# Spreading the first four heads' gate maxima with TensorE in an mLSTM stage, and starting their exponentials ahead of the last gate projection

## The chip, the cores and the metric

One core of a Trainium2 chip runs the whole program. The metric is device time in microseconds (us) of one execution, as the median of the runs. The engines are TensorE (PE, its weight loads as PEld), VectorE (DVE), ScalarE (ACT), GpSimd (POOL) and SyncE (SP), which here issues the DMAs. An instruction stands in line on its engine: whatever is behind a waiting instruction waits too.

## The reference

The program is two layers, each an attention block and a feed-forward block on `x` of 8 batches x 256 rows x 512. The change lies in the third block, an mLSTM attention with 16 heads of 32 columns. With `q` the normalised rows and `k = v` the context, and everything per head:

```
ig = x @ Wi + bi ; fg = x @ Wf + bf            # x = [q, k, v], one number per head and row
cum = cumsum(log_sigmoid(fg))
log_D[s, t] = cum[s] - cum[t] + ig[t]          # for t <= s, else -inf
D = exp(log_D - max_t log_D)
C = (qh @ kh^T) / sqrt(32) * D
h = C / (max(|sum_t C|, exp(-max log_D)) + eps) @ vh
```

followed by a norm over each head's 32 columns. The kernel writes `g = ig - cum` and `m` for the running maximum of `g`, so that `D[s, t] = exp(g[t] - m[s])` for t <= s, and the floor of the denominator is `exp(-(cum + m))`.

## The kernel before

The four blocks of the model run one after the other, each in an instruction block with a barrier behind it. Within the mLSTM block (function `mlstm`) every engine has a program written out by hand, and semaphores order them.

First comes a gate phase over the 8 batches. For batch b TensorE turns the normalised rows (`turn`), ScalarE copies them out of PSUM (`queries`), TensorE projects the gates (`gates`, 16 matmuls), ScalarE adds the bias (`gates` on ACT), and SP stores the turned queries to DRAM (`store_q`) and moves the 2 x 16 gate rows into tiles that hold 64 rows, 4 batches x 16 heads (`gate_rows`). Half n = 0 holds batches 0 to 3 and n = 1 holds batches 4 to 7. When half 0 is complete, ScalarE's `soft_log` and VectorE's `gate_scan` make `g`, the maxima, their negative `negm` and the exponent of the floors `fl`.

Then come the heads, batch by batch, in 4 groups k of 4 heads each; (b, k) names one group. For a group:

- the row of `negm` of each head must stand on all 128 partitions. SP stores `negm` to DRAM (`store_negm`) and reads it back with a DMA that repeats each row 128 times (`decays` on SP, two DMAs of 8 heads and 1 MB each per batch, into `nm`, called `h_negm` in the rows);
- VectorE adds the triangular mask (`mask`, one instruction per group, 128 x 1024);
- ScalarE takes the exponentials with `g` as the bias (`decays` on ACT, 8 instructions per group, into `h_d`);
- TensorE computes query times key (`scores`, into the PSUM tile `qk`, called `h_qk`), VectorE multiplies by the exponentials (`weigh`, two instructions per group, into `h_c`), and TensorE multiplies by the values (`values`, into `h_pv`).

The order is fixed: VectorE does `mask` (0,0) and (0,1) and then for each group `weigh` and the `mask` of two groups later; ScalarE works one group ahead of `weigh`. GpSimd finishes each batch (`finish`). The second half of the gates is scanned in the middle of batch 0 (`soft_log(1)` on ScalarE, `gate_scan(1)` on VectorE).

The names on the way to the first `weigh`: `floors` (exponential of `fl` on ScalarE), `turn_back` (TensorE turns `g` and the floors so that rows lie on partitions), `gate_columns` (VectorE copies both out of PSUM), `stage_g` and `stage_v` (ScalarE copies the batch's bias and values).

## Time and profile before

| | us |
|---|---|
| median of 3 runs | 1248.1 (1247.97 to 1249.54) |
| the profiled execution, its own time | 1251.21 |
| span of its trace | 1249.4 |
| busy in the span: TensorE, VectorE, ScalarE, GpSimd | 1105.2, 835.8, 521.6, 398.5 |

All moments below are us from the start of the span. The mLSTM block runs from about 422 to 630; its gate phase ends at about 468, and its heads follow. The granted clock of TensorE is a share of its full clock: 1.00 is 2.4 GHz and 0.50 is 1.2 GHz.

### The profile page before, as it was taken

The numbers are of one execution on the slowest core, as the hardware profiler recorded it, in microseconds if no ns is written. First come the engines' busy times: TensorE is split into PE (matmuls) and PEld (weight loads), VectorE is DVE, ScalarE is ACT, GpSimd is POOL, SyncE is SP. The second block draws the span as 40 slices with busy tenths as digits, with TensorE's granted clock in tenths as the row PEclk, the third lists the DMA queues.
The fourth block names the chain that finished last, engine by engine and source line by source line (L and its number), as shares of the span: only waits on it lengthen the run. The fifth ranks groups of instructions, "written<-read, shape, count | busy, mean of one in ns | idle before, by whom it ended". The sixth has DMA issues, their size and how long they took to land. (4 is left out here: it accounts for less than half of the span.)

```text
span 1249.4 us, 22248 instructions
## 1 busy us (share of the span) xinstructions
PE 1105.2 (88%) x6269; PEld 832.2 (67%) x6270; DVE 835.8 (67%) x1611; ACT 521.6 (42%) x1099; POOL 398.5 (32%) x322
## 2 busy tenths in 40 slices
PE   6999799878889595999848997899999999999997
PEld 5989666444444355898847774777777777777773
DVE  3448447878786545878647795767677677666646
ACT  1332134166666237888723233433333333333330
POOL 0000000111110110466734001356566555555630
PEclk9999899999999796999968999899999999999999
DMA  7324420010000166665073322678888798777659
GB/s 255 145 108 159 153 99 1 1 17 1 0 0 1 53 232 233 254 235 218 1 257 135 67 78 80 199 187 230 205 211 235 189 243 236 194 191 189 141 99 368
DMA packets 99757, 184.35 MB, mean 148 GB/s; under 512 B 13529, under 2 KB 32345, under 8 KB 99712
## 3 DMA queue, kind: packets, MB, share of 16 engines
q1 hardware_dynamic: 82080, 145.46, 34.0%
q0 software_dynamic: 17632, 38.32, 15.2%
q8 instruction: 24, 0.39, 0.1%
q14 instruction: 21, 0.17, 0.0%
HBM read 137.61 MB, written 50.34 MB: 150 GB/s over the span
## 5 line engine op out<-in xcount | busy, mean ns | idle before, releaser
L2268 POOL DMA_INDIRECT y_d<-tail,x_ox x78 | 163.7, 2099 | 133.2 <-ACT tail L2495 110.4
L2340 PE MATMUL x_h<-x_w_hi,x_t_hi 128*128 x320 | 128.0, 400 | 2.2 <-DVE x_t_lo L2509 2.2
L2341 PE MATMUL x_h<-x_w_lo,x_t_hi 128*128 x320 | 127.8, 399 | 0.0
L2342 PE MATMUL x_h<-x_w_hi,x_t_lo 128*128 x320 | 127.7, 399 | 0.0
L1549 POOL DMA_INDIRECT x_g<-r_d,x_ix x80 | 85.0, 1063 | 132.8 <-issue 115.9
L2509 DVE TENSOR_TENSOR x_w_lo<-w,x_w_hi (+1 forms) x64 | 109.5, 1751 | 2.6 <-ACT x_w_hi L2466 2.6
L210 POOL TENSOR_TENSOR ln_rstd<-ln_ve,powers 128x2 f32<-128x2 f32 (+1 forms) x40 | 26.2, 655 | 266.7 <-DVE ln_ve L204 266.7
L2457 ACT ACTIVATE x_gs<-x_h 128x256 f32<-128x256 f32 x80 | 30.7, 384 | 184.3 <-PE x_h L2342 179.7
L2509 DVE TENSOR_TENSOR x_t_lo<-x_xb,x_t_hi 128x512 fp32r<-128x512 f32 x80 | 55.2, 691 | 41.9 <-ACT x_t_hi L2452 37.8
L1460 DVE SCALAR_TENSOR_TENSOR h_c<-h_qk,h_d 128x768 f32<-128x768 f32 x64 | 58.2, 950 | 28.3 <-ACT h_d L1273 11.7
L2340 PEld LDWEIGHTS x_h<-x_w_hi,x_t_hi 128*128 128x128 f32 x320 | 60.9, 190 | 17.5 <-issue 2.6
L2359 PE MATMUL x_o<-x_w_hi,x_avt_hi 128*128 x160 | 71.7, 448 | 0.9 <-issue 0.7
L2341 PEld LDWEIGHTS x_h<-x_w_lo,x_t_hi 128*128 128x128 f32 x320 | 60.9, 190 | 14.9
L2342 PEld LDWEIGHTS x_h<-x_w_hi,x_t_lo 128*128 128x128 f32 x320 | 60.8, 190 | 14.9
L2509 DVE TENSOR_TENSOR x_avt_lo<-x_ab,x_avt_hi 128x256 fp32r<-128x256 f32 x80 | 33.5, 419 | 54.2 <-ACT x_avt_hi L2462 54.2
L1272 ACT ACTIVATE h_d<-h_negm,h_g 128x256 f32<-128x256 f32 x128 | 63.6, 497 | 10.3 <-DVE h_negm L1449 8.3
L2360 PE MATMUL x_o<-x_w_lo,x_avt_hi 128*128 x160 | 63.3, 396 | 0.0
L577 PE MATMUL p_bank<-wo,z_t 128*128 128x512 f32 x128 | 56.4, 594 | 2.6 <-DVE z_t L633 2.6
L488 PE MATMUL ring<-xt,wg 128*128 128x256 f32 x256 | 56.6, 379 | 0.0
L1383 PE MATMUL h_pv<-h_v,h_c 128*128 128x99 f32 x256 | 54.7, 297 | 0.0
L838 PE MATMUL turn_a<-w2t,f_hqt 128*128 128x512 bf16 x176 | 42.1, 389 | 12.8 <-ACT f_hqt L897 12.8
L597 ACT ACTIVATE z_t<-y_bank,gn_beta,gn_gamma 128x128 f32<-128x128 f32 x64 | 23.2, 474 | 70.3 <-PE y_bank L565 70.3
(427 smaller groups left out, 2693.8 us busy)
## 6 DMA issues: line engine op xcount, KB each, us to landing
w<-in_L_ffn_w SPq DMA_DIRECT2D x32, 1024.0 KB
h_negm<-negm_d SPq DMA_DIRECT2D x16, 1024.0 KB, 7.0
w<-in_L_ffn_w SPq DMA_DIRECT2D x32, 512.0 KB
raw<-in_L_ffn_w SPq DMA_DIRECT2D x3, 2816.0 KB, 17.1
x_res<-in_x SPq DMA_DIRECT2D x8, 512.0 KB, 4.9
ctx_in<-in_ctx SPq DMA_DIRECT2D x8, 512.0 KB, 3.3
kt_d<-ct SPq DMA_DIRECT2D x8, 512.0 KB, 3.0
vc_d<-ctx_in SPq DMA_DIRECT2D x8, 512.0 KB, 2.6
```

Source lines behind the costliest of these rows:

```text
L488: last = nc.tensor.matmul(ring[3 + n][:, j * S:(j + 1) * S], wg[:, k, m * P:(m + 1) * P], xt[:, k, :], start=k == 0, stop=k == KD - 1)
L577: last = nc.tensor.matmul(p_bank[c][:], zt[:, c, k * P:(k + 1) * P], wo[:, k, :], start=k == 0, stop=k == KD - 1)
L1272: nc.scalar.activation(dm[:, k % 2, j, 0:2, :], nm[:, u, h, 0:2, :], ACT.Exp, bias=gst[:, u, 0, h:h + 1])
L1460: nc.vector.scalar_tensor_tensor(cm[:, k % 2, heads], qk[:, heads, 0:3 * P], float(DH) ** -0.5, dm[:, k % 2, heads].rearrange("p j c n -> ...
L1549: nc.gpsimd.indirect_dma_start(out=xg[q][s][:], out_offset=None, in_=r_d, in_offset=bass.IndirectOffsetOnAxis(ap=ix[q][:, s:s + 1], axis=0 ...
L2268: nc.gpsimd.indirect_dma_start(out=y_d[s], out_offset=bass.IndirectOffsetOnAxis(ap=ox[q][:, s:s + 1], axis=0), in_=eo[q][s][:], in_offset= ...
L2340: nc.tensor.matmul(hbank[s], hi[:, k, :], w13p[0][:, at, k, :], start=k == 0, stop=False)
L2341: nc.tensor.matmul(hbank[s], hi[:, k, :], w13p[1][:, at, k, :], start=False, stop=False)
L2342: last = nc.tensor.matmul(hbank[s], lo[:, k, :], w13p[0][:, at, k, :], start=False, stop=k == KD - 1)
L2359: nc.tensor.matmul(obank[s], hi[:, f, :], w2p[0][:, at, f, :], start=f == 0, stop=False)
L2360: nc.tensor.matmul(obank[s], hi[:, f, :], w2p[1][:, at, f, :], start=False, stop=False)
L2509: return nc.vector.tensor_tensor(dst, src, hi.bitcast(F32), ALU.subtract)
```

## The change

Four things change, all at the passage from the gate phase to batch 0 of the heads:

1. For group (0,0) `negm` no longer comes back from DRAM. TensorE multiplies `negm` of half 0 by a column of the identity that is repeated 128 times (`spread_rows`, 4 matmuls of 256 columns), which leaves each head's row on all 128 partitions in two banks of `qk`, and VectorE copies and masks them from there (`first_mask`).
2. The floors of both halves are turned once, at the end of batch 0 (`turn_floors`, `floor_columns`, one `floors()`), and the gates of half 0 without them (`turn_gates`).
3. ScalarE stages the bias and takes the exponentials of (0,0) ahead of the gate bias of batch 7; `turn_gates(0)` and `spread_rows` stand ahead of TensorE's `gates(7)`.
4. SP issues `store_negm(0)` ahead of the loads for batch 0, and the two loads of `negm` (now heads 4 to 7 with 0.5 MB, and heads 8 to 15 with 1 MB) ahead of `gate_rows(7)`.

```diff
+    opening = qk[:, 0:HG // 2, :].rearrange("p j (h s) -> p (j h) s", s=S)
...
             if b == 5:
-                values(0, 0)
+                store_negm(0)
                 sp.wait_ge(q_stored[0], 16)
                 scores(0, 0)
+                values(0, 0)
         store_q(B - 1)
-        store_negm(0)
+        sp.wait_ge(negm_out, 16)
+        decay_rows(0, 0, HG, HF)
+        decay_rows(0, 0, HF, NH)
         gate_rows(B - 1)
-        sp.wait_ge(negm_out, 16)
-        decays(0, 0)
         values(1, 1)
...
-        def floors(n):
-            act.wait_ge(fl_in, n + 1)
-            nc.scalar.activation(fl[part(n)], fl[part(n)], ACT.Exp, scale=-1.0).then_inc(fl_ready, 1)
+        def floors():
+            act.wait_ge(fl_in, 2)
+            nc.scalar.activation(fl[:], fl[:], ACT.Exp, scale=-1.0).then_inc(fl_ready, 1)
...
+        act.wait_ge(t_sb, 1)
+        stage_g(0, 0, 0)
+        decays(0, 0, 0)
         gates(B - 1)
         act.wait_ge(fills, 1)
-        floors(0)
         stage_v(0, 0, 0)
-        act.wait_ge(t_sb, 2)
-        stage_g(0, 0, 0)
-        decays(0, 0, 0)
...
+        def turn_floors():
+            pe.wait_ge(fl_ready, 1)
+            for c in range(CB):
+                last = nc.tensor.transpose(tg[:, 1, c, :], fl[:, c * P:(c + 1) * P], ident[:])
+            last.then_inc(t_ps, 1)
+
+        def spread_rows():
+
+            pe.wait_ge(negm_ready, 1)
+            pe.wait_ge(xt_sb, 2 * B - 2)
+            r = part(0)
+            for j in range(HG):
+                last = nc.tensor.matmul(opening[:, j], ident[r, j:j + 1].to_broadcast([BH // 2, P]), negm[r, :], start=True, stop=True)
+            last.then_inc(spread, 1)
...
+        turn_gates(0)
+        spread_rows()
         gates(B - 1)
-        turn_back(0)
+        pe.wait_ge(xt_sb, 2 * B)
+        pe.wait_ge(masked, 1)
         pe.wait_ge(g_sb, B)
...
+        def floor_columns():
+            nc.vector.tensor_scalar(floor_t, tg[:, 1], M_EPS, None, ALU.add).then_inc(t_sb, 1)
...
+        def first_mask():
+
+            dve.wait_ge(spread, 1)
+            nc.vector.tensor_copy(nm[:, 0, 0:HG, 1, :], opening[:, :, P:S])
+            nc.vector.tensor_tensor(nm[:, 0, 0:HG, 0::2, :], opening.rearrange("p h (c s) -> p h c s", s=P),
+                                    future[:].unsqueeze(1).unsqueeze(1).to_broadcast([P, HG, 2, P]),
+                                    ALU.add).then_inc(masked, 1)
...
-        mask(0, 0, 0)
+        first_mask()
         mask(0, 1, 0)
```

SP's queue at the end of the gate phase, before; `d_ig` and `d_fg` are the gate rows, first of batch 5, then 6, then 7, `qt_d<-m_qt` is `store_q`, and `h_cx`, `h_qt`, `h_kt` are the values, queries and keys of batch 0:

```order
L1137 DMA d_fg<-m_gts 16x256
L1144 DMA h_cx<-vc_d 128x1024
L1154 DMA h_qt<-qt_d 128x1024 [waits m_q_stored0]
L1156 DMA h_kt<-kt_d 128x1024
L1131 DMA qt_d<-m_qt 128x1024 [waits m_xt_sb]
L1137 DMA d_ig<-m_gts 16x256 [waits m_g_sb]
L1137 DMA d_fg<-m_gts 16x256
L1131 DMA qt_d<-m_qt 128x1024 [waits m_xt_sb]
L1141 DMA negm_d<-d_negm 64x256 [waits d_negm_ready]
L1137 DMA d_ig<-m_gts 16x256 [waits m_g_sb]
L1137 DMA d_fg<-m_gts 16x256
L1149 DMA h_negm<-negm_d 128x8x256 [waits d_negm_out]
```

SP's queue at the same place, after the change:

```order
L1139 DMA d_fg<-m_gts 16x256
L1143 DMA negm_d<-d_negm 64x256 [waits d_negm_ready]
L1159 DMA h_qt<-qt_d 128x1024 [waits m_q_stored0]
L1161 DMA h_kt<-kt_d 128x1024
L1146 DMA h_cx<-vc_d 128x1024
L1133 DMA qt_d<-m_qt 128x1024 [waits m_xt_sb]
L1139 DMA d_ig<-m_gts 16x256 [waits m_g_sb]
L1139 DMA d_fg<-m_gts 16x256
L1133 DMA qt_d<-m_qt 128x1024 [waits m_xt_sb]
L1150 DMA h_negm<-negm_d 128x4x256 [waits d_negm_out]
L1150 DMA h_negm<-negm_d 128x8x256
L1139 DMA d_ig<-m_gts 16x256 [waits m_g_sb]
```

The store of `negm` has moved ahead of seven DMAs, and the loads of its rows ahead of the last gate rows.

ScalarE's program behind the gate phase, before; `m_gts` is the gate bias (batches 6 and 7), `d_fl` the floors, `h_v` `stage_v`, `h_g` `stage_g`, and `h_d` the first of the exponentials:

```order
L1242 ACTIVATE m_gts<-h_pv,m_bias 32x256 [waits m_g_ps] x2
L1254 ACT_TABLE_LOAD [waits d_fl_in]
L1254 ACTIVATE d_fl<-d_fl 64x256 [waits h_fills]
L1262 COPY h_v<-h_cx 128x2x16x32 [waits h_v_ld0]
L1258 COPY h_g<-g_t 128x32 [waits d_t_sb]
L1272 ACTIVATE h_d<-h_negm,h_g 128x256 [waits h_masked,h_g_staged]
```

And after the change, from the gate bias of batch 6 to that of batch 7:

```order
L1248 ACTIVATE m_gts<-h_pv,m_bias 32x256 [waits m_g_ps]
L1264 COPY h_g<-g_t 128x32 [waits d_t_sb]
L1278 ACT_TABLE_LOAD [waits h_masked]
L1278 ACTIVATE h_d<-h_negm,h_g 128x256 [waits h_g_staged]
L1279 ACTIVATE h_d<-h_negm,h_g 128x128
L1278 ACTIVATE h_d<-h_negm,h_g 128x256
L1279 ACTIVATE h_d<-h_negm,h_g 128x128
L1278 ACTIVATE h_d<-h_negm,h_g 128x256
L1279 ACTIVATE h_d<-h_negm,h_g 128x128
L1278 ACTIVATE h_d<-h_negm,h_g 128x256
L1279 ACTIVATE h_d<-h_negm,h_g 128x128
L1248 ACTIVATE m_gts<-h_pv,m_bias 32x256 [waits m_g_ps]
```

The exponentials have moved ahead of the last gate bias, and the table load that stands in front of them now carries the wait for the mask.

VectorE from the end of `gate_scan(0)` to the first `weigh`, before:

```order
L1436 TENSOR_TENSOR d_fl<-d_cum,d_m 64x256
L1440 COPY g_t<-d_tg 128x2x64 [waits d_t_ps]
L1441 TENSOR_SCALAR h_kept<-d_tg 128x2x64
L1449 TENSOR_TENSOR h_negm<-h_negm,h_kept 128x4x2x128 [waits h_rows_ld00] x2
L1460 SCALAR_TENSOR_TENSOR h_c<-h_qk,h_d 128x768 [waits h_qk_ps,h_d_ready]
```

And after the change:

```order
L1459 TENSOR_TENSOR d_fl<-d_cum,d_m 64x256
L1463 COPY g_t<-d_tg 128x2x64 [waits d_t_ps]
L1481 COPY h_negm<-h_qk 128x4x128 [waits h_spread]
L1482 TENSOR_TENSOR h_negm<-h_qk,future 128x4x2x128
L1474 TENSOR_TENSOR h_negm<-h_negm,h_kept 128x4x2x128 [waits h_rows_ld00]
L1493 SCALAR_TENSOR_TENSOR h_c<-h_qk,h_d 128x768 [waits h_qk_ps,h_d_ready]
```

The mask of (0,0) is now two instructions that wait for TensorE, and the mask of (0,1), which waits for the DMA, still stands ahead of the first `weigh`.

## Rows read from the trace of the kernel before

**Rows 1.** Who waited for whom from 458 to 483: total, times, longest.

```profile
ACT h_d L1272 <- DVE h_negm L1449: 8.1, 1, 8.1
DVE h_negm L1449 <- DMA h_negm<-negm_d: 7.0, 1, 7.0
```

**Rows 2.** VectorE's instructions in time: start, duration, instruction, idle time and its releaser.

```profile
460.34 0.28 DVE L1435 TENSOR_SCALAR d_negm<-d_m 64x256 f32<-64x256 f32 x1
...
478.39 2.35 DVE L1449 TENSOR_TENSOR h_negm<-h_negm,h_kept 128x1024 f32<-128x1024 f32 x2 [7.01 <-DMA h_negm<-negm_d]
482.62 1.82 DVE L1460 SCALAR_TENSOR_TENSOR h_c<-h_qk,h_d 128x768 f32<-128x768 f32 x2 [1.87 <-ACT h_d L1273]
...
492.46 1.82 DVE L1460 SCALAR_TENSOR_TENSOR h_c<-h_qk,h_d 128x768 f32<-128x768 f32 x2 [4.04 <-PE h_qk L1369]
...
498.46 1.82 DVE L1460 SCALAR_TENSOR_TENSOR h_c<-h_qk,h_d 128x768 f32<-128x768 f32 x2
```

**Rows 3.** SP's DMA issues in time, near the end of the gate phase.

```profile
462.11 0.58 SPq L1144 DMA_DIRECT2D h_cx<-vc_d  x1
...
466.18 0.64 SPq L1141 DMA_DIRECT2D negm_d<-d_negm  x1
...
473.59 1.03 SPq L1149 DMA_DIRECT2D h_negm<-negm_d  x2
```

**Rows 4.** From issue to landing, the two stores of the negated maxima (64 KB each).

```profile
DMA to landing us min/median/max: 2.0/4.7/7.4
```

**Rows 5.** From issue to landing, the 16 loads of repeated rows (1 MB each).

```profile
DMA to landing us min/median/max: 4.8/7.0/14.4
```

**Rows 6.** Single microseconds: stretch, engines' busy time, TensorE clock, DMA share, GB/s.

```profile
472.00:473.00 1.00, 0.63 (x12) 0.33 (x4) 0.00 (x0) 0.00 (x0) 0.00 (x0) 0.50 0.35 131
...
476.00:477.00 1.00, 0.00 (x0) 0.00 (x0) 0.00 (x0) 0.00 (x0) 0.00 (x0) 0.50 1.08 384
```

**Rows 7.** TensorE's matmuls in time: last gates, scores of (0,0) to (0,3).

```profile
464.59 1.91 PE L1349 MATMUL h_pv<-m_kt,m_wraw 128*32 128x256 f32 x8 [1.00 <-DMA m_kt<-kt_d]
...
470.94 1.26 PE L1368 MATMUL h_qk<-h_qt,h_kt 32*128 32x256 f32 x8
...
471.93 0.70 PE L1369 MATMUL h_qk<-h_qt,h_kt 32*128 32x128 f32 x8
...
483.63 1.67 PE L1368 MATMUL h_qk<-h_qt,h_kt 32*128 32x256 f32 x6 [11.00 <-DVE h_c L1460]
...
491.38 0.73 PE L1368 MATMUL h_qk<-h_qt,h_kt 32*128 32x256 f32 x8
...
495.11 0.73 PE L1368 MATMUL h_qk<-h_qt,h_kt 32*128 32x256 f32 x8
```

**Rows 8.** ScalarE's instructions in time: last gate bias, table load, first exponential.

```profile
468.27 0.47 ACT L1242 ACTIVATE m_gts<-h_pv,m_bias 32x256 f32<-32x256 f32 x1 [4.16 <-PE h_pv L1349]
468.75 1.28 ACT L1254 ACT_TABLE_LOAD   x1
...
479.71 0.51 ACT L1272 ACTIVATE h_d<-h_negm,h_g 128x256 f32<-128x256 f32 x1 [8.07 <-DVE h_negm L1449]
```

**Rows 9.** VectorE reading PSUM, by shape: count, busy, mean ns, idle before.

```profile
L387 DVE COPY wht<-ring 128x512 f32<-128x512 f32 x1 | 0.7, 692 | 8.4 <-PE ring L437 8.4
...
L1441 DVE TENSOR_SCALAR h_kept<-d_tg 128x128 f32<-128x128 f32 x2 | 0.6, 289 | 0.0
```

**Rows 10.** From the second scores on: columns as in rows 6.

```profile
483.60:490.50 6.90, 6.87 (x37) 6.41 (x37) 4.82 (x5) 6.58 (x17) 0.00 (x0) 0.50 0.96 344
```

**Rows 11.** GpSimd in time: the power in `finish` of batches 0, 1 and 2.

```profile
517.09 5.42 POOL L1210 TENSOR_TENSOR tail<-tail,powers 128x32 f32<-128x32 f32 x1 [9.56 <-DVE tail L1478]
...
534.62 5.42 POOL L1210 TENSOR_TENSOR tail<-tail,powers 128x32 f32<-128x32 f32 x1 [4.87 <-DVE tail L1478]
...
552.13 5.42 POOL L1210 TENSOR_TENSOR tail<-tail,powers 128x32 f32<-128x32 f32 x1 [4.60 <-DVE tail L1478]
```

**Rows 12.** Between the first two of these powers: columns as in rows 6.

```profile
521.00:537.00 16.00, 14.57 (x117) 13.42 (x115) 10.21 (x16) 11.38 (x31) 10.58 (x6) 0.79 0.53 195
```

**Rows 13.** VectorE at the barrier behind the mLSTM block.

```profile
630.69 1.29 DVE L197 BATCH_NORM_STATS2 ln_st<-x_res 128x6 f32<-128x512 f32 x2 [10.65 <-PEq L166]
```

More of the change, by code:

```diff
@@ L1095, in mlstm @@
     v_ld = [sem(f"h_v_ld{u}") for u in range(2)]
+    spread = sem("h_spread")
     (fills, dve_step, g_staged, v_staged, masked, d_ready, qk_ps, c_ready, pv_ps, h_sb, h_read, scaled,
@@ L1145, in values, with decay_rows @@
                          vc_d[ds(b, 1)].rearrange("b p n -> p (b n)")).then_inc(v_ld[u], 16)
+        def decay_rows(b, u, lo, hi):
+            sp.dma_start(nm[:, u, lo:hi, 0:2, :].rearrange("p h c s -> p h (c s)"),
+                         negm_d[ds(b * NH + lo, hi - lo), :].rearrange("(o h) s -> o h s", o=1)
+                         .partition_broadcast(P).rearrange("p o h s -> p (o h) s")).then_inc(rows_ld[u][lo // HF], 16)
         def decays(b, u):
             for f in range(2):
-                sp.dma_start(nm[:, u, HF * f:HF * (f + 1), 0:2, :].rearrange("p h c s -> p h (c s)"),
-                             negm_d[ds(b * NH + HF * f, HF), :].rearrange("(o h) s -> o h s", o=1)
-                             .partition_broadcast(P).rearrange("p o h s -> p (o h) s")).then_inc(rows_ld[u][f], 16)
+                decay_rows(b, u, HF * f, HF * (f + 1))
         def scores(b, u):
@@ L1300, in batch @@
                 if first and k == 3:
-                    floors(1)
+                    floors()
                 if k:
@@ L1310, in batch @@
             if first:
-                act.wait_ge(t_sb, 4)
+                act.wait_ge(t_sb, 3)
         queries(0)
@@ L1351, in gates, with turn_gates @@
             last.then_inc(g_ps, 1)
-        def turn_back(n):
+        def turn_gates(n):
             r = part(n)
-            for j, (src, ready) in enumerate(((g, g_ready), (fl, fl_ready))):
-                pe.wait_ge(ready, n + 1)
-                for c in range(CB):
-                    last = nc.tensor.transpose(tg[:, j, c, r], src[r, c * P:(c + 1) * P], ident[r, r])
-                last.then_inc(t_ps, 1)
+            pe.wait_ge(g_ready, n + 1)
+            for c in range(CB):
+                last = nc.tensor.transpose(tg[:, 0, c, r], g[r, c * P:(c + 1) * P], ident[r, r])
+            last.then_inc(t_ps, 1)
+        def turn_floors():
+            pe.wait_ge(fl_ready, 1)
+            for c in range(CB):
+                last = nc.tensor.transpose(tg[:, 1, c, :], fl[:, c * P:(c + 1) * P], ident[:])
+            last.then_inc(t_ps, 1)
+        def spread_rows():
[5 more added lines that the diff above has]
+            last.then_inc(spread, 1)
         def scores(b, k, u):
@@ L1396, in batch @@
             if first:
-                turn_back(1)
+                turn_gates(1)
+                turn_floors()
         pe.wait_ge(w_sum, 1)
@@ L1438, in gate_columns @@
         def gate_columns(n):
-            dve.wait_ge(t_ps, 2 * n + 2)
+            dve.wait_ge(t_ps, 2 * n + 1)
             nc.vector.tensor_copy(g_t[:, :, part(n)], tg[:, 0, :, part(n)]).then_inc(t_sb, 1)
-            nc.vector.tensor_scalar(floor_t[:, :, part(n)], tg[:, 1, :, part(n)], M_EPS, None, ALU.add).then_inc(t_sb, 1)
+        def floor_columns():
+            nc.vector.tensor_scalar(floor_t, tg[:, 1], M_EPS, None, ALU.add).then_inc(t_sb, 1)
         steps = Steps(dve, dve_step)
@@ L1496, in batch @@
                 gate_columns(1)
-                dve.wait_ge(t_sb, 4)
+                floor_columns()
+                dve.wait_ge(t_sb, 3)
         a_steps = Steps(dve, a_step)
```

## The prediction

> **What bounds the kernel now.** The change touches one passage, so I read the views in this order: who waited for whom around it, then each engine's instructions in time, the DMA landings and the traffic by single microseconds, and last what paces the batches behind it.
>
> The longest waits between 458 and 483 form one chain [rows 1]. The maxima of half 0 are ready on VectorE at 460.34 + 0.28 = 460.6, but the first mask starts at 478.39, released by the load of the repeated rows [rows 2]. Between these moments lie DMAs only: the store of `negm` is issued at 466.18, and the load that waits for it at 473.59 [rows 3], which is the store's 7.4 us to landing [rows 4]; the first load then takes 473.59 + 4.8 = 478.39 [rows 5]. Behind the masks come the exponentials, ScalarE having waited 8.07 us for the first of them [rows 8], and the first `weigh` at 482.62 [rows 2]. TensorE had finished the scores of (0,0) at 471.93 + 0.70 = 472.6 and stood for 11.00 us until `weigh` freed a bank [rows 7]. So the first `weigh` is the moment to predict, and its limit is the DMA queue.
>
> The store took 7.4 us because the queue was full: the other store of the same size took 2.0 us [rows 4]. Traffic ends at about 472.0 + 131/384 = 472.3, and at full flow the queue moves 384 GB/s of such rows [rows 6].
>
> **The new passage, step by step.** Up to 463.6 nothing differs on TensorE: `gates(6)` ends there, 1.00 us before `gates(7)` starts at 464.59, when its keys land [rows 7].
>
> TensorE: `turn_gates(0)` is two transposes, some 0.4 us as an estimate from the 8 matmuls in 1.91 us [rows 7], to 464.0. `spread_rows` is 4 matmuls of 256 columns. The nearest row is the same width and type, 8 in 1.91 us, so 4 x 0.24 = 1.0 us, and with the first weight load I take 1.2; at half clock it would be 2.0. It ends at 465.2. `gates(7)` starts then instead of 464.59 and ends 0.6 to 0.7 us later than before, at 468.9.
>
> VectorE: `first_mask` copies 128 x 512 from PSUM, 0.69 us by the one row of that shape [rows 9], and masks 128 x 1024, 2.35/2 = 1.2 us [rows 2]. It ends at 465.3 + 1.9 = 467.2.
>
> ScalarE: the table load now carries the wait for the mask, so its 1.28 us [rows 8] lies behind the wait: to 468.5. The 8 exponentials take 482.6 - 479.7 = 2.9 us, from the first of them to the `weigh` that they release [rows 2, 8]: to 471.4. Then the gate bias of batch 7, 0.47 us [rows 8], to 471.9, against 468.74 before. Only now may TensorE start the scores of (0,0); at half clock they take 470.94 to 472.6, 1.7 us [rows 7], so they end at 473.6.
>
> SP: `store_negm(0)` takes the place at 462.11, where the values of batch 0 were issued [rows 3]. It lands 2.0 us later in an empty queue and 7.4 us later at worst [rows 4]: 464.1 to 469.5. SP reaches its wait after as many issues as it had made by the end of the old store, at 466.18 + 0.64 = 466.8, and issues the loads there or at 469.5. Both moments are before 472.3, when the earlier traffic is through; since the same bytes are ahead of the loads as before, I let the queue decide. Heads 4 to 7 are 0.52 MB, 0.52/0.384 = 1.4 us, and so moved by 473.7. To this comes the time from the last byte to the release. The 1 MB load took 4.8 us, of which 2.7 moved bytes; 2.1 us are left for both ends, and I take 0.4 of them for the far end (bounds 0 and 2.1). The rows land at 474.1 (473.7 to 475.8).
>
> VectorE again: `mask` (0,1) still stands ahead of the first `weigh`, and takes 474.1 to 475.3. By then the exponentials (471.4) and the first scores (about 473) are there, so **the first `weigh` starts at 475.3 instead of 482.62, 7.3 us earlier**; the bounds of the landing give 5.6 to 7.7.
>
> **What follows.** Heads 8 to 15 need another 1.05/0.384 = 2.7 us and land at 476.8; VectorE asks for them behind the first `weigh`, which takes 1.82 us for both halves [rows 2], at 477.1. This cover is only 0.3 us thick, but a late landing first meets TensorE's slack: the third `weigh` waited 4.04 us for TensorE and not for masks [rows 2]. `gate_rows(7)` is issued at about 472 instead of 468.8 and queued behind 1.57 MB of loads; it lands at about 477.5, and ScalarE asks for it when it has done the exponentials of (0,2), at 477.1 + 1.2 + 2.9 = 481.2. If that cover were gone, each late microsecond would count. `stage_v` moves ahead of nothing that waits for it: `values` (0,0) come behind the scores of (0,1), at about 478.8. The floors of half 0 drop out here at no gain, since nothing there is on the path, and return in batch 0's end as a `floor_columns` twice as wide. The narrow one took 0.289 us; the copy of 512 took 0.692 [rows 9], so 0.40/384 x 128 = 0.13 us more, on the path at the end of batch 0.
>
> TensorE's clock is what I know least. It is at half from about 470.7 and still at half in 483.6 to 490.5, with dense work [rows 10]; at 491.38 the scores run in 0.73 us instead of 1.26 [rows 7]. If it comes back as long after the first `weigh` as before, all of batch 0 moves by 7.3.
>
> Does the gain last? The batches behind are paced by the circle of GpSimd and ScalarE. The powers in `finish` start 17.53 and 17.51 us apart [rows 11] and hardly differ, although the clock stood at 0.79 over most of the first interval [rows 12]. Nothing in them hangs on an absolute time, and the next block begins at a barrier, with VectorE idle for 10.65 us until then [rows 13]. So the sum is -7.3 + 0.1 = **-7.2 us**: the profiled execution's 1251.2 would be 1244.0, and the median, 3.1 us below that execution, 1248.1 - 7.2 = **1240.9 us**.
>
> **The rivals.**
>
> *The loads don't wait for the traffic ahead.* If they move at once, the rows land at best 4.8 us behind their issue, as the 1 MB load did [rows 5]: 466.8 + 4.8 = 471.6. The mask is done at 472.8, and the scores of (0,0), whose first half is there at about 473, decide: 9.4 us earlier, 1238.8. For it speaks only that the loads are issued 5 us before the traffic ends; against it, that the small store took 7.4 us under the same load [rows 4]. The Trainium skill, page "DMA: Bandwidth & Descriptors", section "Anatomy of one DMA — SWDGE (gpsimd) path", prices a DMA at about 2.0 us plus its bytes over 436 GB/s. By that the half load takes an estimated 3.2 us, the scores would again decide, and the time would be 1238.8. The trace agrees with that sum for the lone store (2.0 us) and not for the one under load; the same page, section "Two DMAs through the same engine are not ordered", says that the descriptors of one queue start in order, which is the forecast's side.
>
> *The clock comes back earlier.* With full clock from the second scores on, `weigh` (0,2) would wait for its exponentials alone, and `weigh` (0,3) for ScalarE, which has four short instructions (the three of `soft_log(1)` and a copy of results, 0.47 us each by the gate bias [rows 8]), two table loads and 8 exponentials to do behind 481.2: 481.2 + 1.9 + 2.6 + 2.9 = 488.6 against 498.46 [rows 2], 9.9 us earlier: 1238.3. For it speaks that TensorE's pause ahead of its dense work shrinks from 11.00 us to about 2.5; against it, that the pauses are still there.
>
> *The rows of heads 4 to 7 come late*, because the queue is shared with what follows them: landing at 478.3 as before leaves only the mask of (0,0) and its exponentials saved, `weigh` at 479.6, 3.0 us earlier: 1245.2.
>
> *The change does not do what it says.* With a landing of 14.4 us, the worst row [rows 5], the rows come at 481.2, `weigh` (0,0) at 482.4, and the time is 1248. Then the spread moved a wait from group (0,0) to (0,1).
>
> *Slower.* The half-clock stretch outlasts batch 0. Scores and values of a group take 491.38 - 483.63 = 7.75 us at half clock and 495.11 - 491.38 = 3.73 at full [rows 7], 4.0 us for each more slow group. The gain of 7.2 is eaten with the second, and with the third the kernel is 4.8 us slower: 1252.9. Over 0.2% slower begins at 2.4 such groups, about 19 us more of half clock than before; against it, the work during which the clock came back before is unchanged.
>
> **Chances.** The forecast 0.58, no waiting for traffic 0.08, an earlier clock 0.17, late rows 0.09, no effect 0.05, slower 0.03. Differences under 0.2%, 2.5 us, can't be told from none here. Faster by more: the first three and most of the late rows, 0.90; same 0.07; slower 0.03. The forecast's own range is 1239.4 to 1242.5, from the landing's bounds and about a microsecond for the profile standing for the median. The range of 8 in 10 takes in both cases of a larger gain and stops short of the late rows: 1237.4 to 1244.6.
>
> **What would show it.** In the trace of after: the spread at 464.0 to 465.2; `first_mask` ending at 467.2; a table load from 467.2, behind the wait; the loads issued near 466.8; VectorE then idle until about 474.1, released by the DMA and not by TensorE or ScalarE; `weigh` (0,0) at 475.3; the first power in `finish` at 517.1 - 7.2 = 509.9, and the next ones 17.5 us apart. The prediction is wrong if the rows land before 473 or after 476, if TensorE's clock differs over batch 0, or if the barrier at 630.7 moves by another amount than the first `weigh`.

## The result

| | median, us | runs | lowest to highest |
|---|---|---|---|
| before, timed beside it | 1249.54 | 5 | 1247.97 to 1252.17 |
| after | 1243.50 | 5 | 1241.27 to 1243.81 |

The ratio is 0.9953, with a 95% interval of 0.9937 to 0.9968: 5.9 us faster, between 4.0 and 7.9. The forecast was 7.2 us less, 1240.9 us, in a range of 1237.4 to 1244.6. The measured 1243.5 lies in that range of 8 in 10, and 1 us above the narrower one that the prediction gave its own forecast, 1239.4 to 1242.5.

The profiled execution of after took 1243.72 us with a span of 1241.9, against 1251.21 and 1249.4. Because the two traces are shifted against each other ahead of the change, I count from one moment that both have: **A**, the start of the subtraction that makes `negm` of half 0 on VectorE. A is 460.34 in before [rows 2] and 457.44 in after.

| from A, us | before | after | difference |
|---|---|---|---|
| first rows by DMA land | 18.05 | 14.71 | -3.34 |
| first `weigh` | 22.28 | 15.85 | -6.43 |
| third `weigh` | 32.12 | 25.54 | -6.58 |
| first power in `finish` | 56.75 | 50.30 | -6.45 |
| barrier behind the block | 170.35 | 163.90 | -6.45 |

So the passage gave 6.45 us, and what it gave at the first `weigh` arrived at the barrier. The span shows 7.5 because A itself came 2.9 us earlier and the rest behind the barrier ran 1.85 us longer (618.7 to 620.6). The change touches neither place. A lay between 457.4 and 460.3 in the twelve traces of this study, and the rest took 616.7 to 620.6, so I count neither as an effect. From the median beside it, 1249.54 - 6.45 = 1243.1, and 1243.5 was measured.

### The profile page after: what moved, and what is told of

The parts are those of the page before. It is cut to its first block and busy times, and to the rows that moved or that the text cites. A ratio compares the mean times of both kernels' runs of the same rounds, so it can differ in the third digit from the quotient of the medians.

```text
span 1241.9 us, 22244 instructions
## 1 busy us (share of the span) xinstructions
PE 1109.2 (89%) x6258; PEld 835.1 (67%) x6276; DVE 836.4 (67%) x1611; ACT 521.5 (42%) x1098; POOL 401.7 (32%) x322
## 5 line engine op out<-in xcount | busy, mean ns | idle before, releaser
L2302 POOL DMA_INDIRECT y_d<-tail,x_ox x78 | 166.5, 2135 | 133.9 <-ACT tail L2529 104.2
L1402 PE MATMUL h_pv<-h_v,h_c 128*128 128x99 f32 x256 | 56.0, 303 | 0.0
L1403 PE MATMUL h_pv<-h_v,h_c 128*128 128x99 f32 x256 | 53.4, 293 | 0.0
```

Of the source, the lines that this page charges most:

```text
L2302: nc.gpsimd.indirect_dma_start(out=y_d[s], out_offset=bass.IndirectOffsetOnAxis(ap=ox[q][:, s:s + 1], axis=0), in_=eo[q][s][:], in_offset= ...
```

## The profile after

VectorE in time (start, duration, instruction, idle time and its releaser), to be read against [rows 2]. Lines 1481 and 1482 are `first_mask`, 1474 is `mask`, 1493 is `weigh`, 1466 is `floor_columns`:

```profile
457.44 0.28 DVE L1458 TENSOR_SCALAR d_negm<-d_m 64x256 f32<-64x256 f32 x1
...
462.98 0.69 DVE L1481 COPY h_negm<-h_qk 128x512 f32<-128x512 f32 x1 [1.49 <-PE h_qk L1378]
463.59 1.21 DVE L1482 TENSOR_TENSOR h_negm<-h_qk,future 128x1024 f32<-128x1024 f32 x1
472.15 1.22 DVE L1474 TENSOR_TENSOR h_negm<-h_negm,h_kept 128x1024 f32<-128x1024 f32 x1 [7.35 <-DMA h_negm<-negm_d]
473.29 1.82 DVE L1493 SCALAR_TENSOR_TENSOR h_c<-h_qk,h_d 128x768 f32<-128x768 f32 x2
...
482.98 1.82 DVE L1493 SCALAR_TENSOR_TENSOR h_c<-h_qk,h_d 128x768 f32<-128x768 f32 x2 [3.71 <-PE h_qk L1388]
...
492.04 0.42 DVE L1466 TENSOR_SCALAR h_kept<-d_tg 128x256 f32<-128x256 f32 x1
...
621.34 1.29 DVE L197 BATCH_NORM_STATS2 ln_st<-x_res 128x6 f32<-128x512 f32 x2 [10.65 <-PEq L166]
```

VectorE's longest wait on the way to the first `weigh` is still one for the repeated rows, 7.35 us where it was 7.01, but only the mask of the second group hangs on it now. The exponentials of the first group no longer stand behind it: between the masks and the first `weigh` before, VectorE waited 1.87 us for them [rows 2]; here `weigh` follows at once.

TensorE (spread; scores of (0,0); the scores behind the first `weigh`) and ScalarE (table load, first exponential, last gate bias) in time, against [rows 7] and [rows 8]:

```profile
461.00 1.94 PE L1378 MATMUL h_qk<-d_negm,ident 64*128 64x256 f32 x8
...
469.65 0.74 PE L1387 MATMUL h_qk<-h_qt,h_kt 32*128 32x256 f32 x8 [3.14 <-ACT m_gts L1248]
470.16 0.45 PE L1388 MATMUL h_qk<-h_qt,h_kt 32*128 32x128 f32 x8
474.30 1.67 PE L1387 MATMUL h_qk<-h_qt,h_kt 32*128 32x256 f32 x6 [3.68 <-DVE h_c L1493]
```

```profile
464.88 1.28 ACT L1278 ACT_TABLE_LOAD   x1 [3.14 <-DVE h_negm L1482]
466.17 0.51 ACT L1278 ACTIVATE h_d<-h_negm,h_g 128x256 f32<-128x256 f32 x1
...
468.66 0.39 ACT L1279 ACTIVATE h_d<-h_negm,h_g 128x128 f32<-128x128 f32 x1
468.95 0.45 ACT L1248 ACTIVATE m_gts<-h_pv,m_bias 32x256 f32<-32x256 f32 x1
```

The table load waits 3.14 us for the mask and takes its 1.28 us behind that wait. The TensorE row of the spread says x8 where the code issues 4 matmuls.

SP's issues, and below them the time from issue to landing of the two stores of `negm`, against [rows 3] and [rows 4]:

```profile
459.21 0.59 SPq L1143 DMA_DIRECT2D negm_d<-d_negm  x1
...
463.87 2.22 SPq L1150 DMA_DIRECT2D h_negm<-negm_d  x2
469.43 0.52 SPq L1139 DMA_DIRECT2D d_ig<-m_gts  x1
```

```profile
DMA to landing us min/median/max: 2.0/2.5/3.1
```

The store of half 0 lands in 3.1 us instead of 7.4, ahead of SP's wait; the loads go out 6.43 us behind A instead of 13.25.

Windows (stretch, busy time of TensorE, its weight loads, VectorE, ScalarE and GpSimd, TensorE's granted clock, DMA share, GB/s), against [rows 6] and [rows 10]:

```profile
470.00:471.00 1.00, 0.61 (x16) 0.42 (x8) 0.00 (x0) 0.34 (x1) 0.00 (x0) 1.00 1.07 381
471.00:472.00 1.00, 0.00 (x0) 0.00 (x0) 0.00 (x0) 0.00 (x0) 0.00 (x0) 0.68 1.08 376
474.00:481.00 7.00, 6.70 (x36) 6.24 (x37) 5.26 (x6) 6.87 (x18) 0.00 (x0) 0.50 1.05 398
482.00:483.00 1.00, 1.00 (x18) 0.88 (x19) 0.02 (x1) 0.90 (x2) 0.00 (x0) 1.00 0.96 340
```

Just ahead of the landing the queue moves 381 and 376 GB/s, as much as it did there before (384 [rows 6]). The clock is at its full level in the scores of (0,0), falls while TensorE waits for the first `weigh`, stays at 0.50 through the dense work behind it, and is back at 482.

GpSimd's power in `finish` of batches 0, 1 and 2, against [rows 11]:

```profile
507.74 5.42 POOL L1216 TENSOR_TENSOR tail<-tail,powers 128x32 f32<-128x32 f32 x1 [9.55 <-DVE tail L1511]
525.26 5.42 POOL L1216 TENSOR_TENSOR tail<-tail,powers 128x32 f32<-128x32 f32 x1 [4.85 <-DVE tail L1511]
542.77 5.42 POOL L1216 TENSOR_TENSOR tail<-tail,powers 128x32 f32<-128x32 f32 x1 [4.59 <-DVE tail L1511]
```

They stand 17.52 and 17.51 us apart, as before.

## The experiments

Theory A, in the expectations, is the account of the prediction: two things end the wait ahead of the first `weigh`, the place of `negm`'s store and loads in the DMA queue and the work that still stands behind their landing, and batches behind it keep what is gained. What speaks against it, and the numbers by it, each expectation states itself. Moments below are from A, each row of them from one trace; the ratios are to runs of before timed beside each kernel.

| | rows land | `weigh` 1 | `weigh` 3 | `weigh` 4 | power 1 | barrier | ratio to before, 95% |
|---|---|---|---|---|---|---|---|
| before | 18.05 | 22.28 | 32.12 | 38.12 | 56.75 | 170.35 | |
| after | 14.71 | 15.85 | 25.54 | 31.54 | 50.30 | 163.90 | 0.9953, 0.9937 to 0.9968 |
| e1 queue alone | 15.81 | 20.03 | 29.38 | 35.39 | 54.01 | 168.25 | 0.9969, 0.9957 to 0.9981 |
| e2 spread alone | 18.23 | 19.37 | 28.95 | 34.95 | 53.71 | 167.36 | 0.9973, 0.9962 to 0.9984 |
| e3 loads early | 11.85 | 12.99 | 22.21 | 29.20 | 47.96 | 161.60 | 0.9919, 0.9901 to 0.9936 |
| e3b next rows too | 11.25 | 13.00 | 22.29 | 28.29 | 47.05 | 161.24 | 0.9928, 0.9911 to 0.9944 |
| e8 queue, no spread | 12.18 | 16.40 | 26.03 | 32.02 | 50.66 | 164.27 | 0.9960, 0.9946 to 0.9974 |
| e6 spread twice | 14.54 | 15.68 | 26.31 | 32.31 | 51.08 | 164.68 | one execution, 1243.45 us |
| e4 weigh first | 14.0 | 13.07 | 22.36 | 28.92 | 52.82 | 166.46 | 0.9954, 0.9938 to 0.9971 |
| e4b floors ahead | 14.6 | 12.85 | 22.20 | 29.57 | 50.32 | 164.53 | one execution, 1244.26 us |
| e5 busy TensorE | 14.12 | 15.26 | 21.93 | 28.46 | 52.61 | 166.23 | 0.9971, 0.9960 to 0.9982 |
| e7 both | 11.34 | 13.15 | 19.82 | 26.24 | 46.28 | 161.27 | 0.9923, 0.9906 to 0.9940 |

In e4 and e4b no instruction stood waiting when the rows landed, so their landing is the load's issue plus its time to landing. Differences of under 1.5 us between kernels are read from the moments, since the intervals of the ratios overlap there. The moments scatter too: with the same queue ahead of it the half load landed at 14.71, 14.54 and 14.12 (after, e6, e5), and at 11.85, 11.25 and 11.34 (e3, e3b, e7), so some 0.6 us between two landings can't be told from none.

### e1: the queue's order alone

Before, with the new order on SP and no spread:

```diff
             if b == 5:
-                values(0, 0)
+                store_negm(0)
                 sp.wait_ge(q_stored[0], 16)
                 scores(0, 0)
+                values(0, 0)
         store_q(B - 1)
-        store_negm(0)
-        gate_rows(B - 1)
         sp.wait_ge(negm_out, 16)
         decays(0, 0)
+        gate_rows(B - 1)
```

> The kernel before with the new order of SP alone: the store of the negated maxima ahead of the loads of batch 0, and the two loads of the repeated rows (8 heads, 1 MB each) ahead of the last gate rows; no spread on TensorE, floors and ScalarE's order as before. Moments count from the start of the instruction that makes the negated maxima of half 0 (before: first weigh at 22.3, first power of finish at 56.8; changed kernel: 15.9 and 50.3). Theory A (the queue's order and its bytes set when the rows land, and the spread takes the mask and the exponentials of the first group off that path): the 1 MB load lands 1.4 us behind the changed kernel's half load, at 16.1, then a mask of 1.2 and exponentials of 2.9 follow: first weigh at 20.2, 2.1 us earlier than before, total about 1247. Rival B (the queue's order does it all): first weigh at about 15.9, total 6 us lower. Rival C (the spread does it all): first weigh at 22.3, no change.

VectorE in time, the masks behind the landing and the first `weigh`:

```profile
474.59 2.35 DVE L1449 TENSOR_TENSOR h_negm<-h_negm,h_kept 128x1024 f32<-128x1024 f32 x2 [4.78 <-DMA h_negm<-negm_d]
478.81 1.82 DVE L1460 SCALAR_TENSOR_TENSOR h_c<-h_qk,h_d 128x768 f32<-128x768 f32 x2 [1.87 <-ACT h_d L1273]
```

The rows land 2.24 us earlier than before, and the first `weigh` moves by 2.25. From the landing to `weigh` it is 4.22 us as before (4.23): two masks and 1.87 us of waiting for exponentials. That is theory A's 20.2, and neither rival's 15.9 or 22.3.

### e2: the spread alone

After, with SP's queue of before:

```diff
             if b == 5:
-                store_negm(0)
+                values(0, 0)
                 sp.wait_ge(q_stored[0], 16)
                 scores(0, 0)
-                values(0, 0)
         store_q(B - 1)
+        store_negm(0)
+        gate_rows(B - 1)
         sp.wait_ge(negm_out, 16)
         decay_rows(0, 0, HG, HF)
         decay_rows(0, 0, HF, NH)
-        gate_rows(B - 1)
```

> The changed kernel with SP's order of before: the store behind the last store of queries, the loads behind the last gate rows (still 4 heads and 8 heads). Moments as above. Theory A: the loads are issued at 13.3 as before, the half load needs 1.4 us less than the 4.8 of the 1 MB load, lands at 16.7, mask 1.2: first weigh at 17.9, 4.4 us earlier than before and 2.0 later than the changed kernel; with the 2.1 of the queue alone it makes up the whole. Rival B: first weigh at 22.3, no gain. Rival C: 15.9, the whole gain.

VectorE in time, the mask of (0,1) and the first `weigh`:

```profile
475.62 1.22 DVE L1474 TENSOR_TENSOR h_negm<-h_negm,h_kept 128x1024 f32<-128x1024 f32 x1 [10.97 <-DMA h_negm<-negm_d]
476.76 1.82 DVE L1493 SCALAR_TENSOR_TENSOR h_c<-h_qk,h_d 128x768 f32<-128x768 f32 x2
```

Theory A's size missed: 4.4 us were expected and 2.91 came. The landing did not move at all (18.23 against 18.05): the store lands 7.6 us behind its issue, behind the same traffic, and the half load then takes 475.62 - 471.11 = 4.5 us where the full one took 4.8 [rows 5], a difference inside the scatter. All of the 2.91 is the work behind the landing, 1.14 us instead of 4.23.

The two halves now add up to the whole, if each is split at the landing. Behind the landing the spread saves 4.23 - 1.14 = 3.09. At the landing the queue's order saves 2.24 (e1), and halving the first load saves another 15.81 - 14.71 = 1.10 where the load is issued behind traffic; on the quiet queue of e2 it saved 0.3 from issue. 3.09 + 2.24 + 1.10 = 6.43, which is the whole change. The two terms at the landing make up its 3.34 by construction; what e2 adds is that the 3.09 are there without the queue's order. Neither half alone is the cause. What e2 keeps is all of the change but SP's order: the floors' move and ScalarE's new order were not tried apart from the spread.

### e3 and e3b: the loads further ahead

After, with the loads issued behind the wait for the store, ahead of the last query stores (e3):

```diff
                 scores(0, 0)
                 values(0, 0)
+                sp.wait_ge(negm_out, 16)
+                decay_rows(0, 0, HG, HF)
+                decay_rows(0, 0, HF, NH)
         store_q(B - 1)
-        sp.wait_ge(negm_out, 16)
-        decay_rows(0, 0, HG, HF)
-        decay_rows(0, 0, HF, NH)
         gate_rows(B - 1)
```

> The changed kernel with the loads of the repeated rows issued right behind the queries, keys and values of batch 0, ahead of two stores of queries and the gate rows of batch 6. Theory A (a load lands when the bytes ahead of it are through): 1 MB less is ahead, the half load lands some 3.5 us earlier, at about 11, and the first weigh waits for the scores of the first group instead, at about 12.9, 3.0 us earlier than in the changed kernel; first power near 47.3. Rival D (a load takes its own time from its issue, 8.3 us as in the changed kernel): landing at about 13.3, first weigh at 14.5, 1.4 us earlier.

VectorE of e3 in time, the first mask behind a DMA, `weigh`, and the first mask of batch 1:

```profile
470.68 1.22 DVE L1474 TENSOR_TENSOR h_negm<-h_negm,h_kept 128x1024 f32<-128x1024 f32 x1 [4.88 <-DMA h_negm<-negm_d]
471.82 1.82 DVE L1493 SCALAR_TENSOR_TENSOR h_c<-h_qk,h_d 128x768 f32<-128x768 f32 x2
...
483.76 1.22 DVE L1474 TENSOR_TENSOR h_negm<-h_negm,h_kept 128x1024 f32<-128x1024 f32 x1 [0.90 <-DMA h_negm<-negm_d]
```

From issue to landing the load took 470.68 - 463.72 = 7.0 us, so rival D's 8.3 from any issue is out. The rows landed at 11.85, later than theory A's 11, and the first `weigh` waited for them and not for scores, as A had it: that it starts at 12.99 where 12.9 was expected is in part luck. 2.86 us of landing have become 2.86 us of `weigh`, 2.34 of the first power and 2.30 of the barrier. The last row shows where the 0.5 us went: the mask of the first group of batch 1 waits 0.90 us for its rows, which are now the late ones. So e3b moves those as well, ahead of the values, queries and keys of batch 1:

```diff
         gate_rows(B - 1)
+        decays(1, 1)
         values(1, 1)
         scores(1, 1)
-        decays(1, 1)
```

> e3_loads_early with the loads of the repeated rows of batch 1 ahead of its values, queries and keys. Theory A (bytes ahead in the queue): they land some 4 us earlier, the mask of (1,0) no longer waits 0.9 us for them, fourth weigh at 28.3 instead of 29.2, first power at 47.0 instead of 48.0. Rival: the mask still waits, no change.

VectorE of e3b in time, the first `weigh` and the first mask of batch 1:

```profile
470.53 1.82 DVE L1493 SCALAR_TENSOR_TENSOR h_c<-h_qk,h_d 128x768 f32<-128x768 f32 x2 [0.52 <-PE h_qk L1388]
...
481.56 1.21 DVE L1474 TENSOR_TENSOR h_negm<-h_negm,h_kept 128x1024 f32<-128x1024 f32 x1
```

The mask of batch 1 waits no more, the fourth `weigh` starts at 28.29 and the first power at 47.05. Of the 0.91 us that it is ahead of e3 there, 0.36 is left at the barrier, since its last interval between powers is 0.6 us longer; the totals of e3 and e3b can't be told apart. `weigh` (0,0) now waits for TensorE's scores, and landing is no longer its limit. Both versions beat before. Against after, the interval of e3 (to 0.9936) just clears that of after (from 0.9937) and that of e3b (to 0.9944) does not; at the barrier the two are 2.3 and 2.7 us ahead of it.

### e8: is the spread still needed?

Before, without the spread, with the queue of e3b (the store ahead of the batch's queries, keys and values, the loads right behind them, `decays(1, 1)` ahead):

```diff
             if b == 5:
-                values(0, 0)
+                store_negm(0)
                 sp.wait_ge(q_stored[0], 16)
                 scores(0, 0)
+                values(0, 0)
+                sp.wait_ge(negm_out, 16)
+                decays(0, 0)
         store_q(B - 1)
-        store_negm(0)
         gate_rows(B - 1)
-        sp.wait_ge(negm_out, 16)
-        decays(0, 0)
+        decays(1, 1)
         values(1, 1)
         scores(1, 1)
-        decays(1, 1)
```

> The kernel before, without any spread, with the queue of e3b_next_rows: store early, loads right behind the queries, keys and values of batch 0, rows of batch 1 ahead of its values. Theory A: the 1 MB load lands 1.4 us behind the half load of e3b_next_rows, at 12.6, mask 1.2 and exponentials 2.9 follow, first weigh at 16.7 (before 22.3, changed kernel 15.9, e3b 13.0), first power at about 50.8. So the queue alone would give nearly what the whole change gives. Rival C (the spread is what matters): first weigh above 19.

VectorE of e8 in time, the masks behind the landing and the first `weigh`:

```profile
472.20 2.35 DVE L1449 TENSOR_TENSOR h_negm<-h_negm,h_kept 128x1024 f32<-128x1024 f32 x2 [1.23 <-DMA h_negm<-negm_d]
476.42 1.82 DVE L1460 SCALAR_TENSOR_TENSOR h_c<-h_qk,h_d 128x768 f32<-128x768 f32 x2 [1.87 <-ACT h_d L1273]
```

VectorE's wait for the rows is 1.23 us where it was 7.01 [rows 2]. The first `weigh` is at 16.40 and the first power at 50.66, within 0.6 us of the whole change (15.85 and 50.30) by moving lines in one queue. This queue goes further than that of the change, so e8 is not the change less its spread. What the spread adds to this order is 16.40 - 13.00 = 3.4 us (e3b): 0.93 of it is the half load's earlier landing (12.18 to 11.25), the other 2.47 the work behind the landing.

### e6: what the spread costs

After, with every matmul of the spread issued twice:

```diff
-            for j in range(HG):
+            for j in list(range(HG)) * 2:
```

> The changed kernel with the four spread matmuls issued twice, 1.9 us more on TensorE ahead of the last gates. Theory A (the spread and what hangs on it end 2 to 3 us ahead of the first weigh, which waits for the rows of the second group): first weigh within 0.3 of 15.9. Rival: the spread is on the path, first weigh at about 17.8.

VectorE in time, `first_mask`'s copy and the mask of (0,1):

```profile
465.70 0.69 DVE L1481 COPY h_negm<-h_qk 128x512 f32<-128x512 f32 x1 [3.22 <-PE h_qk L1378]
...
473.14 1.22 DVE L1474 TENSOR_TENSOR h_negm<-h_negm,h_kept 128x1024 f32<-128x1024 f32 x1 [5.61 <-DMA h_negm<-negm_d]
```

The copy starts 7.10 behind A instead of 5.54, and the first `weigh` at 15.68 instead of 15.85. The spread is not on the path: the wait for the rows takes up all of its delay. The first power came 0.78 us later than in after (51.08), as the third `weigh` did (26.31 against 25.54). TensorE's granted clock was back at 1.00 28.5 us behind A, where in after it was 24.1, which would account for it; that was not tried by itself.

### e4 and e5: the two waits that are left in batch 0

After the change the third `weigh` still waits 3.71 us for TensorE at half clock. e4 puts the first `weigh` ahead of the mask that waits for the DMA; e5 gives TensorE matmuls into a free bank to do in its two pauses, 7 ahead of the scores of (0,0) and 8 behind them.

e4:

```diff
         first_mask()
-        mask(0, 1, 0)
...
                 weigh(b, k)
+                if first and k == 0:
+                    mask(m, 1, u)
```

> The changed kernel with VectorE's first weigh ahead of the mask of group (0,1), so that the wait for the load stands behind it. Theory E (behind the first weigh TensorE's half-clock work sets batch 0): first weigh at about 12.9, when the scores are there, TensorE starts its dense work 3 us earlier, second weigh unchanged at 18.9, third weigh at 22.4 instead of 25.5, first power at about 47.7 instead of 50.3. Rival F (the rows of group (0,1), its mask and exponentials set batch 0): first weigh at 12.9, but third weigh and first power within 0.5 us of the changed kernel.

e5:

```diff
+        def filler(count):
+            for _ in range(count):
+                nc.tensor.matmul(pvb[0][:].rearrange("p c h w -> p (c h w)")[:, 0:S], ident[:], xn[:, 0, 0:S], start=True, stop=True)
...
+        pe.wait_ge(g_sb, B - 1)
+        filler(7)
         pe.wait_ge(xt_sb, 2 * B)
...
                 scores(b, k, u)
+                if first and k == 0:
+                    filler(8)
```

> The changed kernel with matmuls of no use (7 and 8, 128 x 128 x 256, into the PSUM tile that the values of (0,0) overwrite later) in TensorE's two waits around the first scores. Theory G (TensorE's clock at half, which it falls to in these waits, is what batch 0 still pays): the clock stays at 1.00, the third weigh comes at about 22 instead of 25.5 and no longer waits long for TensorE, the first power at about 47.7 instead of 50.3. Rival H (batch 0 is set by VectorE and ScalarE, and TensorE's clock does not matter): first power within 0.5 of 50.3. The fillers may hold up the second scores by up to half a microsecond.

In batch 0 both did it: the third `weigh` started at 22.36 and 21.93 instead of 25.54. TensorE's clock in e5 stood at its full level where it had fallen in after:

```profile
470.00:472.00 2.00, 2.00 (x22) 1.50 (x21) 0.00 (x0) 1.19 (x2) 0.00 (x0) 1.00 1.05 386
...
476.00:478.00 2.00, 2.00 (x21) 1.86 (x18) 2.00 (x3) 1.91 (x6) 0.00 (x0) 1.00 1.02 418
...
488.00:490.00 2.00, 0.00 (x0) 0.00 (x0) 1.96 (x2) 2.00 (x7) 0.00 (x0) 0.85 0.18 27
490.00:492.00 2.00, 1.38 (x10) 1.00 (x14) 0.63 (x2) 1.78 (x4) 0.00 (x0) 0.50 0.86 261
```

But the first power came at 52.82 and 52.61, 2.3 to 2.5 us later than in after, although `weigh` was 3 us ahead: the 47.7 of theories E and G failed, and so did the rivals' 50.3. The last two windows show where it went: TensorE, now earlier, has nothing to do for 3.4 us at the end of batch 0, until ScalarE has made the floors, and its clock falls there. TensorE's rows of e4 and of e5 at this place:

```profile
490.57 0.69 PE L1369 MATMUL d_tg<-ident,d_fl 128*128 128x128 f32 x2 [3.46 <-ACT d_fl L1260]
```

```profile
490.62 0.69 PE L1369 MATMUL d_tg<-ident,d_fl 128*128 128x128 f32 x2 [3.42 <-ACT d_fl L1260]
```

In after the same wait was 0.59 us and the clock stayed at 1.00. The half-clock stretch did not go; it moved from batch 0 to batch 1, and there the sixth `weigh` waits 3.72 us (e4) and 3.98 us (e5) for scores.

What neither theory had is that ScalarE sets when the floors come. Its first exponential of (0,1) and its exponential of the floors, in after and in e4:

```profile
473.41 0.51 ACT L1278 ACTIVATE h_d<-h_negm,h_g 128x256 f32<-128x256 f32 x1 [3.07 <-DVE h_negm L1474]
...
489.84 0.40 ACT L1260 ACTIVATE d_fl<-d_fl 128x256 f32<-128x256 f32 x1
```

```profile
474.08 0.51 ACT L1278 ACTIVATE h_d<-h_negm,h_g 128x256 f32<-128x256 f32 x1 [3.34 <-DVE h_negm L1474]
...
490.11 0.40 ACT L1260 ACTIVATE d_fl<-d_fl 128x256 f32<-128x256 f32 x1
```

Between these two ScalarE waits 0.26 us in after, and in e4 and e5 for nothing that its view shows. It starts behind the mask of (0,1), which needs the landed rows, so the floors' exponential comes at 32.40 from A in after and hardly earlier in e4 (32.08) and e5 (31.62); with the rows landed early (e3b) it comes at 29.25. So of the 3 us that `weigh` was ahead, 0.6 (e4) and 1.1 (e5) were left at the fifth `weigh` behind the floors.

### e4b: the floors ahead

e4, with ScalarE's `floors()` moved ahead of the first exponentials of batch 1:

```diff
             for k in range(NG):
+                if first and k == 3:
+                    floors()
                 if k < NG - 1:
                     decays(b, k + 1, u)
...
-                if first and k == 3:
-                    floors()
```

> e4_weigh_first with the exponential of the floors ahead of the exponentials of (1,0) on ScalarE. Theory (in e4 the gain was lost because TensorE waited 3.46 us for the floors at the end of batch 0 and its clock fell to half for the first groups of batch 1): that wait shrinks to under 1 us, the clock stays at 1.00 from 482 on, the first power comes at about 48 instead of 52.8. Rival (VectorE's new order holds up batch 1 by itself): first power stays above 52.

TensorE of e4b at the floors:

```profile
488.93 0.44 PE L1369 MATMUL d_tg<-ident,d_fl 128*128 128x128 f32 x2 [1.12 <-ACT d_fl L1260]
```

The wait shrank from 3.46 to 1.12 us and the first power came to 50.32, 2.5 us earlier than in e4, but no earlier than in after, and the clock still fell behind it. Neither theory's number came. Moving the floors ahead gave 2.5 us of e4's loss back, in one execution; that the half-clock stretch takes the rest is a reading of the sixth `weigh`, which still waited 2.51 us for scores, and was not tried by itself.

### e7: early rows and a busy TensorE

e3b with the matmuls of e5 (7 and 2) and 6 more ahead of `turn_floors`:

```diff
                 turn_gates(1)
+                pe.wait_ge(h_sb, 2)
+                filler(6, 1)
                 turn_floors()
```

> e3b_next_rows with fillers on TensorE in all three waits: 7 behind the last gates, 2 behind the first scores, 6 ahead of the turn of the floors at the end of batch 0. Theory G (e5 lost its gain because TensorE, earlier by then, waited 3.42 us for the floors and its clock fell to half in batch 1): the clock stays at 1.00 from the gates to batch 1, third weigh at 19.6 instead of 22.3, fourth at 26.1 instead of 28.3, and this time the gain is kept: first power at 44.9 instead of 47.1, about 2 us less in total than e3b_next_rows. Rival: batch 1 takes the gain back whatever the clock does, first power at 47 or later.

VectorE's third and fifth `weigh`, a window at the end of batch 0 and one in batch 2, and GpSimd's fourth and fifth power:

```profile
478.02 1.82 DVE L1503 SCALAR_TENSOR_TENSOR h_c<-h_qk,h_d 128x768 f32<-128x768 f32 x2 [0.86 <-PE h_qk L1392]
...
489.63 1.82 DVE L1503 SCALAR_TENSOR_TENSOR h_c<-h_qk,h_d 128x768 f32<-128x768 f32 x2 [0.46 <-PE h_qk L1392]
```

```profile
488.00:490.00 2.00, 1.94 (x24) 1.65 (x25) 1.00 (x3) 1.75 (x5) 0.00 (x0) 1.00 1.01 384
...
555.00:560.00 5.00, 5.00 (x33) 4.49 (x32) 1.96 (x6) 2.54 (x7) 2.95 (x1) 0.50 1.10 395
```

```profile
557.05 5.42 POOL L1216 TENSOR_TENSOR tail<-tail,powers 128x32 f32<-128x32 f32 x1 [4.87 <-DVE tail L1521]
575.92 5.42 POOL L1216 TENSOR_TENSOR tail<-tail,powers 128x32 f32<-128x32 f32 x1 [5.96 <-DVE tail L1521]
```

The third and fourth `weigh` came as expected with the clock kept (19.82 and 26.24, 2.5 and 2.1 us ahead of e3b). The fifth is only 0.81 us ahead (31.43 against 32.24), because it stands behind the floors, and ScalarE does these behind the exponentials of batch 1, at 29.41 from A here and 29.25 in e3b. The first power was 0.77 ahead of e3b, between the two expectations. Later one interval between powers took 18.87 us instead of 17.5, with the clock at 0.50 over 555 to 560, where e3b had 0.85. With e3b's last interval 0.6 us longer, the two were level at the barrier (161.27 against 161.24). So once the rows are early, what the clock gives at the third and fourth `weigh` is in the main lost at the floors: ScalarE's order of work is next. Why this run's clock fell later was not tried, nor whether that is what made the interval longer.

## Why the prediction was right, and where it was wrong

The mechanism held. What was mis-sized is the time from the last byte to the release, one term of the landing.

| step, from A in us | predicted | measured |
|---|---|---|
| spread ends | 4.86 | 5.50 |
| `first_mask` ends | 6.86 | 7.36 |
| table load ends | 8.16 | 8.72 |
| exponentials of (0,0) end | 11.06 | 11.61 |
| scores of (0,0) end | 13.26 | 13.17 |
| loads issued | 6.46 | 6.43 |
| rows of heads 4 to 7 land | 13.76 | 14.71 |
| first `weigh` | 14.96 | 15.85 |
| first power | 49.56 | 50.30 |

(Predicted: the moments of the prediction less 460.34; measured: the rows above less 457.44.)

- **The landing: 0.95 us later than taken, inside its bounds** (13.4 to 15.5 from A). The prediction let the queue decide and took 0.4 of the 2.1 us that were left for both ends of a load; by the same sum, if the traffic ahead ended as supposed, which was not measured apart, the far end took 0.4 + 0.95 = 1.35. This is the whole miss at the first `weigh` (0.89), and I took the low end of the term without a row that spoke for it.
- **The 1.4 us that half a load should save in the queue** were 1.10 in a full queue (e1 against after) and 0.93 between e8 and e3b, from landing to landing, and 0.3 on the quiet queue of e2, each from a pair of single traces.
- **The spread: 1.94 us instead of 1.2.** The code issues 4 matmuls, and the trace shows 8 records. The same holds for the gates: the 16 matmuls that the section on the kernel speaks of are 8 in the code (a loop over 2 x 4) and 16 records. I divided 1.91 us by 8 records and multiplied by 4 instructions. The Trainium skill, page "FP8 and Floating Point Precision", section "TensorE Precision Notes", says that a true FP32 product takes 4 passes through the array; by that, and if a pass takes one column per cycle of the full clock of 2.4 GHz, 4 matmuls of 256 columns take an estimated 4 x 4 x 256 / 2400 = 1.7 us, and the trace's 1.94 us agrees far better with it than with my 1.2. It cost nothing: e6 doubles the spread and the first `weigh` stays.
- **The exposed table load** was right, 1.28 us behind the wait, and covered, since exponentials (11.61) and scores (13.17) were both there before the mask of (0,1).
- **TensorE's clock in the scores of (0,0)** was predicted at half and was full (470 to 471); the gate bias that releases them ended 0.4 us later than predicted, and they still ended 0.1 us early: two misses that cancel, by luck, and off the path as well.
- **The covers held.** The rows of heads 8 to 15 were there when asked for, the last gate rows (issued 469.43) made `soft_log(1)` wait for nothing, and `floor_columns` took 0.42 us as predicted (0.40).
- **The gain lasted**: -6.43, -6.45 and -6.45 at the first `weigh`, the first power and the barrier, and intervals of 17.5.
- **The total.** Of the 2.6 us between 1240.9 and 1243.5, 1.4 is the median of before, which was 1249.54 in the runs beside it and 1248.1 where the forecast started; 0.75 is -6.45 for -7.2; 0.4 remains, less than the runs scatter.

The rivals. *Loads not waiting for the traffic* fell: from issue to landing the half load took 472.15 - 463.87 = 8.3 us, and moving it up the queue (e3, e3b) moved its landing by 2.9 and 3.5 us, which is the forecast's side. The estimate of 3.2 us by the Trainium skill, page "DMA: Bandwidth & Descriptors", section "Anatomy of one DMA — SWDGE (gpsimd) path", is one for DMAs that GpSimd issues, where SP issued these, and it does not fit here: 8.3 us behind traffic, 4.5 in e2's quiet queue. *An earlier clock* did not come: the dense work began 16.86 from A and scores ran at full speed again 24.46 from A, against 23.29 and 31.04 before [rows 7], so the third `weigh` kept its wait (3.71 us, 4.04 before [rows 2]). e5 made the rival true by force: its fourth `weigh` came at 28.46, where the rival's sum of ScalarE's work had 488.6, 28.3 from A. What the rival left out is the floors behind that: a TensorE that is early in batch 0 pauses for them at its end, and the gain is lost in batch 1. *Late rows* and *no effect* fell with the landing at 14.71, where they needed 18.0 and 20.9. *Slower by the clock* fell with the clock back after the same work as before. The prediction's sentence that the clock hardly matters to the batches behind held for the 17.5 us intervals, while the interval with the long half-clock stretch in e7 was 1.4 us longer, without a run that shows the one to be the cause of the other.

## What to carry to other kernels

When a wait ends with a DMA, split it into the landing and the work that stands behind the landing; price an edit at each, since two edits can be worth more together than their sum alone (here 6.43 us at the first `weigh`, against 2.25 and 2.91). Before building a way around a DMA, look at what stands ahead of it in its queue: here moving the small store and the loads far up (e8) gave nearly what the whole change gave, and that move together with the spread (e3, e3b) gave the most. And an engine made early at one place will wait at the next; ask what it waits for there before counting the gain.
